# One-hot tables of a sort with the subtile as innermost index, made by one comparison

### Which function is being tuned?

```python
row, col = ei[0], ei[1]                      # src, dst
filt = silu(rbf @ Wf1 + bf1) @ Wf2 + bf2
msg = x[col] * filt
agg = segment_sum(msg, row, num_segments=N)
h = silu(agg @ Wu1 + bu1) @ Wu2 + bu2
...
e = relu((x[dst] - x[src]) @ theta_w.T + theta_b + x[src] @ phi_w.T + phi_b)
out = segment_max(e, dst, num_segments=N)
```

### What was edited?

The tables' two inner indices change places: subtile `g` is innermost, so the entries of one value for the four subtiles stand side by side. A list `iota_g` holds each value four times, the parts are copied to bf16, and one `tensor_tensor` comparison makes all four tables of a part, in place of four `tensor_scalar` comparisons. TensorE and the look-up on VectorE read one subtile's table with a step of four elements. In placing, the parts are copied twice, since `earlier` still takes the f32 ones.

```diff
--- before.py
+++ after.py
@@ -130,7 +130,6 @@
 
 
         iota_f = sb("iota_f", [P, LO])
-        iota_b = sb("iota_b", [P, LO], BF16)
         row_id = sb("row_id", [P, 2])
         ident = sb("ident", [P, P])
         ident_b = sb("ident_b", [P, P], BF16)
@@ -181,8 +180,10 @@
         parts = sb("parts", [P, 2, 2, SUB])
         msg_hot = sb("msg_hot", [P, KC * TE])
         msg = msg_hot[:, :].rearrange("p (c e) -> p c e", c=KC)
-        hot_hi = msg_hot[:, :].bitcast(BF16).rearrange("p (s g k) -> p s g k", s=2, g=SUB)
-        hot_lo = sb("hot_lo", [P, 2, SUB, LO], BF16)
+        hot_hi = msg_hot[:, :].bitcast(BF16).rearrange("p (s k g) -> p s k g", s=2, g=SUB)
+        hot_lo = sb("hot_lo", [P, 2, LO, SUB], BF16)
+        iota_g = sb("iota_g", [P, LO, SUB], BF16)
+        part_b = sb("part_b", [P, 2, 2, SUB], BF16)
         high_row = sb("high_row", [P, 2, TE], BF16)
         hot_hi_t = sb("hot_hi_t", [P, 2, 2, TE], BF16)
         acc_earlier = sb("acc_earlier", [P, 2 * SUB * D])
@@ -587,8 +588,8 @@
             def add_counts(s, last_sem):
                 for g in range(SUB):
                     for c in range(2):
-                        mm = pe.matmul(tab_bank[0:min(P, HI - c * P), c * LO:(c + 1) * LO], hot_hi[:, s, g, c * P:min((c + 1) * P, HI)],
-                                       hot_lo[:, s, g, :], start=False, stop=(g == SUB - 1 and c == 1),
+                        mm = pe.matmul(tab_bank[0:min(P, HI - c * P), c * LO:(c + 1) * LO], hot_hi[:, s, c * P:min((c + 1) * P, HI), g],
+                                       hot_lo[:, s, :, g], start=False, stop=(g == SUB - 1 and c == 1),
                                        skip_group_check=True)
                 mm.then_inc(last_sem, 1)
 
@@ -664,7 +665,7 @@
                             pe.matmul(to, hot, tab_hi[:, s, c * LO:(c + 1) * LO], start=(c == 0), stop=False)
                             pe.matmul(to, hot, tab_lo[:, s, c * LO:(c + 1) * LO], start=False, stop=False)
                         for e in range(g + 1):
-                            mm = pe.matmul(to, earlier[:, s, e, g * P:(g + 1) * P], hot_lo[:, s, e, :],
+                            mm = pe.matmul(to, earlier[:, s, e, g * P:(g + 1) * P], hot_lo[:, s, :, e],
                                            start=False, stop=(e == g))
                         if g % 2:
                             mm.then_inc(so["looked_up"], 1)
@@ -987,7 +988,7 @@
             dve.memset(zeros_b[:, :], 0.0).then_inc(s_const_v, 1)
             dve.memset(same_row[:, 0, 0:1], 0.0).then_inc(s_const_v, 1)
             dve.wait_ge(s_const, 8)
-            dve.tensor_copy(iota_b[:, :], iota_f[:, :]).then_inc(s_const_v, 1)
+            dve.tensor_copy(iota_g[:, :, :], iota_f[:, :].rearrange("p (k a) -> p k a", a=1).to_broadcast([P, LO, SUB])).then_inc(s_const_v, 1)
             dve.tensor_copy(ident_b[:, :], ident[:, :]).then_inc(s_const_v, 1)
             dve.tensor_copy(before_b[:, :], before[:, :]).then_inc(s_const_v, 1)
             dve.wait_ge(s_key_in, 16 * 10)
@@ -1007,21 +1008,22 @@
 
                 def body(t):
                     wait(dve, so[used], t.n - 1)
-                    dve.tensor_copy(parts[:, t.slot(2), :, :], part_f[:, bass.ds(t.n, 1), :, :].rearrange(
-                        "p a c s -> p (a c) s")).then_inc(so[parts_sem], 1)
+                    at = part_f[:, bass.ds(t.n, 1), :, :].rearrange("p a c s -> p (a c) s")
+                    if parts_sem == "parts_s":
+                        dve.tensor_copy(parts[:, t.slot(2), :, :], at)
+                    dve.tensor_copy(part_b[:, t.slot(2), :, :], at).then_inc(so[parts_sem], 1)
                 return body
 
             def high_hots(t, so, parts_sem):
                 s = t.slot(2)
                 dve.wait_ge(so[parts_sem], t.n + 1)
-                for g in range(SUB):
-                    dve.tensor_scalar(hot_hi[:, s, g, 0:HI], iota_b[:, 0:HI], parts[:, s, 0, g:g + 1], None, ALU.is_equal)
+                dve.tensor_tensor(hot_hi[:, s, 0:HI, :], iota_g[:, 0:HI, :],
+                                  part_b[:, s, 0:1, :].to_broadcast([P, HI, SUB]), ALU.is_equal)
 
             def low_hots(t, so, hot_sem):
                 s = t.slot(2)
-                for g in range(SUB):
-                    mm = dve.tensor_scalar(hot_lo[:, s, g, :], iota_b[:, :], parts[:, s, 1, g:g + 1], None, ALU.is_equal)
-                mm.then_inc(so[hot_sem], 1)
+                dve.tensor_tensor(hot_lo[:, s, :, :], iota_g[:, :, :],
+                                  part_b[:, s, 1:2, :].to_broadcast([P, LO, SUB]), ALU.is_equal).then_inc(so[hot_sem], 1)
 
             def sort(a, so):
                 def count_high(t):
@@ -1102,7 +1104,7 @@
                             dve.wait_ge(so["looked_up"], 2 * t.n + g // 2 + 1)
                         mm = dve.tensor_tensor_reduce(
                             out=picked[:, g, :], in0=place_bank[g // 2][:, (g % 2) * LO:(g % 2 + 1) * LO],
-                            in1=hot_lo[:, s, g, :], scale=1.0, scalar=0.0, op0=ALU.mult, op1=ALU.add,
+                            in1=hot_lo[:, s, :, g], scale=1.0, scalar=0.0, op0=ALU.mult, op1=ALU.add,
                             accum_out=place_f[:, s, g:g + 1])
                         if g % 2:
                             mm.then_inc(so["place_found"], 1)
```

### What did one profiled run look like?

The page is one execution under the profiler, slowest core; times in us unless marked ns, Lnnn a source line. Parts: engine busy times, 40 slices in busy tenths (PEclk is TensorE's granted clock), DMA queues, the critical chain, the costliest instruction groups (busy, mean ns, idle before and its releaser), DMA issues.

```text
span 2474.5 us, 35279 instructions
## 1 busy us (share of the span) xinstructions
PE 1911.2 (77%) x8206; PEld 1187.1 (48%) x8271; DVE 1655.3 (67%) x5641; ACT 1006.0 (41%) x2163; POOL 1542.3 (62%) x1703
## 2 busy tenths in 40 slices
PE   3699999959898898677777777747677677777675
PEld 2488888846556556322222222224444444444442
DVE  5999999968888888767777777714434443443443
ACT  0033333313434434366666666634334334334332
POOL 2067777764444443566666666547777777777774
PEclk9999999979999999899999999968788787887787
DMA  1011111145566565288888888832223333333331
GB/s 50 33 56 67 65 66 61 65 127 166 163 177 173 162 176 185 89 289 298 294 303 299 289 302 290 289 110 69 75 82 84 84 85 88 89 89 89 87 92 53
DMA packets 242131, 353.21 MB, mean 143 GB/s; under 512 B 109307, under 2 KB 167475, under 8 KB 241962
## 3 DMA queue, kind: packets, MB, share of 16 engines
q0 software_dynamic: 65856, 141.45, 18.2%
q10 hardware_dynamic: 54004, 128.11, 14.2%
q1 hardware_dynamic: 122230, 83.20, 13.1%
HBM read 210.72 MB, written 180.54 MB: 158 GB/s over the span
## 4 chain that ended last, share of the span: by engine, by line
DVE 26%; issue 21%; POOL 20%; PE 12%; ACT 9%; DMA 9%; DVEq 1%; SPq 1%; POOLq 1%; ACTq 0%
PE bank L734 7%; POOL node_x_all L502 7%; POOL out_dram L511 6%; POOL gathered_all L502 6%; DMA layer_all<-d_sorted,node_i 4%; ACT node_x_all L929 4%; DMA out_dram<-node_x_all 4%; ACT layer_all L931 3%; DVE layer_all L1278 3%; DVE msg_hot L1018 3%; DVE hot_lo L1023 3%; DVE picked L1103 3%; DVE pay_t L1118 2%; DVE gathered_all L1191 2%; PE bank L745 2%
## 5 line engine op out<-in xcount | busy, mean ns | idle before, releaser
L539 POOL DMA_INDIRECT layer_all<-d_sorted,node_i x392 | 391.3, 998 | 192.9 <-issue 106.3
L502 POOL DMA_INDIRECT gathered_all<-in_x_dram,ends_i x196 | 196.9, 1004 | 248.6 <-DVE ends_i L1140 196.0
L1363 DVE TENSOR_TENSOR_SCAN layer_all<-same_row,layer_all 128x512 f32<-128x512 f32 x98 | 125.6, 1283 | 284.4 <-ACT layer_all L977 284.4
L929 ACT ACTIVATE node_x_all<-bank,neg,inv 128x256 f32<-128x256 f32 x392 | 224.7, 573 | 207.8 <-DVE neg L1309 207.8
L502 POOL DMA_INDIRECT node_x_all<-x_tab,ends_i x196 | 251.6, 1283 | 59.7 <-issue 58.5
L773 PE MATMUL bank<-layer_all,ident 128*128 128x512 f32 x392 | 202.0, 639 | 73.6 <-DVE layer_all L1278 73.5
L494 POOL DMA_INDIRECT sorted<-pay_t,place_i x196 | 193.1, 985 | 87.3 <-issue 80.8
L502 POOL DMA_INDIRECT gathered_all<-x_tab,ends_i x196 | 188.6, 962 | 92.2 <-issue 63.5
L511 POOL DMA_INDIRECT out_dram<-layer_all,tail_i x196 | 199.8, 1019 | 73.0 <-issue 57.9
L931 ACT ACTIVATE layer_all<-bank,neg,inv 128x256 f32<-128x256 f32 x392 | 225.9, 576 | 0.0
L769 PE MATMUL bank<-node_x_all,ident 128*128 128x512 f32 x392 | 202.7, 599 | 18.3 <-DVE bn_tmp L1245 12.7
(11 more groups left out here) (183 smaller groups left out, 3964.2 us busy)
## 6 DMA issues: line engine op xcount, KB each, us to landing
node_x_all<-in_x_dram SPq DMA_DIRECT2D x97, 512.0 KB, 5.4
x_tab<-layer_all ACTq DMA_DIRECT2D x97, 512.0 KB, 3.3
out_dram<-node_x_all ACTq DMA_DIRECT2D x97, 512.0 KB, 5.9
edge<-sorted SPq DMA_DIRECT2D x49, 520.0 KB, 4.3
d_sorted<-layer_all ACTq DMA_DIRECT2D x49, 512.0 KB, 4.8
layer_all<-d_sorted,node_i POOLq DMA_INDIRECT x392
sorted<-pay_t,place_i POOLq DMA_INDIRECT x196, 2.5
gathered_all<-in_x_dram,ends_i POOLq DMA_INDIRECT x196
```

What stands on the lines that cost most here:

```text
L502: pool.indirect_dma_start(out=to[:, g, :], out_offset=None, in_=table, in_offset=bass.IndirectOffsetOnAxis(ap=idx[g], axis=0)).then_inc(do ...
L539: pool.indirect_dma_start(out=node_d[0:rows, s, j, :], out_offset=None, in_=d_sorted, in_offset=bass.IndirectOffsetOnAxis(ap=node_i[0:rows ...
L929: act.activation(node_x[0:rows, s, j, :], z(j, rows), ACT.Identity, scale=inv[0:rows, s, 1, j:j + 1], bias=neg[0:rows, s, 1, j:j + 1])
```

### How long did it take before?

| what | value |
|---|---|
| median of 3 runs | 2476.68 us (2470.63 to 2478.74) |
| the profiled execution's own time | 2476.25 us |
| span of its profile | 2474.5 us |
| granted TensorE clock, mean over the span | 0.913 |
| busy: TensorE / VectorE / GpSimd / ScalarE | 77% / 67% / 62% / 41% |
| DVE, share of the chain that ended last | 26% |

### Did it help?

Change in run time: +4.5%.

| what | before | after |
|---|---|---|
| median | 2477.27 us (4 runs) | 2587.24 us (2585.36 to 2589.28, 4 runs) |
| ratio | | 1.0454, 95% interval 1.0437 to 1.0471 |
| span of the profiled execution | 2474.5 us | 2583.6 us |
| granted TensorE clock, mean | 0.913 | 0.917 |

The account below looks back on a forecast made before the run. VectorE was taken to bound counting, with VectorE and TensorE both nearly full in placing. The sum was 2476.7 - 7 (placing begins earlier) - 5 (within placing) = 2464 us, range 2449 to 2500.

Parts of the forecast that it names:

- TensorE's products with the tables in the new layout kept their pace: Counting and placing: TensorE's products reading the tables with a step of four elements cost no more, 0 us in the sum.
- the danger: Placing: at half rate, a tile's 18 TensorE products would cost about 2 us on a nearly full engine; held less likely.
- The rate of the comparison: VectorE, both stretches: 16-bit packed comparisons run at twice the f32 rate, 0.60 + 0.46 us plus the copy, about 1.15 us a tile.
- The feared other side: Either stretch: comparison at the f32 rate, 1.20 + 0.92 us a tile, 0.6 more, some 55 us in all, about 2532 us.
- Counting 0.43 us a tile shorter: Counting, bound by VectorE: a tile falls from 1.58 to about 1.15 us, so counting ends some 20 us earlier.
- Placing begins about 7 us earlier, held by a load: Between counting and placing: GpSimd's attribute rows wait for their load at 110.43 us, so placing begins about 7 us earlier, not 20.
- 0.1 us a tile gained within placing: Placing, 49 tiles with VectorE and TensorE both nearly full: 0.1 us less a tile, 5 us in all.

### Why was the prediction wrong?

The prediction was 2464 us, a gain of about 12 us; measured were 2587 us, a loss of 110.

**The main cause.** The 18 matmuls of a placing tile that stream the low one-hot table, and the eight of a counting tile, take about 0.225 us each in place of 0.11, because their moving operand is now read with a step of four 16-bit elements. In placing that is about 101 us of the 110; most of the rest is counting, after which placing began 6.7 us later. With the low table alone in the new layout the kernel took 2589.27 us, ratio 1.0459 to before; with the high table alone, 0.9988; with the low table's step cut from four elements to two, 1.0003.

**The step that failed** is the one where TensorE's products with the tables in the new layout kept their pace. The prediction named the danger, that reading with a step of four elements halves the pace, and priced it rightly, about 2 us a placing tile (2.1 measured). But it called this less likely, put it at nothing in the sum, and ended the range at 2500. None of the rows that it rested on showed a 16-bit moving operand read with a step, so "less likely" had no measured ground. And it knew the exposure: TensorE was busy 400 of the 413 us of placing, so 2 us a tile, about 100 us in all, had little idle time to hide in.

The Trainium skill, "SBUF — State Buffer", in its specifications, gives 16-byte lines and says that two hits on a line are enough for full bandwidth. By that rule a step of 8 bytes, two 16-bit elements to a line, would have been free. Here it was not: 0.225 against 0.11 us. Four to a line (the step of 4 bytes) ran at 0.113 us. The measurement decides; whether lines are the mechanism no run here shows.

**The rate of the comparison**, one instruction for all four tables of a part, was estimated rightly as twice that of an f32 operation that takes 1.20 us for 1024 elements. The 1024 elements of the low tables cost VectorE 0.61 us and the 784 of the high ones 0.47 to 0.51, against estimates of 0.60 and 0.46. The feared other side, the comparison at the f32 rate and about 2532 us in all (its 0.6 us in each of 98 tiles come to 59 us rather than 55), did not happen. The Trainium skill, "VectorE: DVE Perf Modes", in the section on what auto-detection checks, has this operation at twice the rate when every tensor is 16-bit with step one; the 0.61 us agree with it.

**Counting 0.43 us a tile shorter**, 1.15 us in place of 1.58: it became longer, 1.84 us, because TensorE's eight products, 1.8 us together, now pace it. VectorE itself has work for 1.24 us of that, not far from the forecast, and waits 0.60 us for the products.

**Placing begins about 7 us earlier, held by a load.** In the changed kernel it began 6.7 us later, so this was not put to the test there. With the high table alone in the new layout it was: counting ended 8.9 us earlier and placing began 6.0 us earlier. The size was about right, but the gate named was the wrong one, so the size was luck: the prediction took the load of the edge attributes (landing at 110.4 us in the kernel before, at 109.9 in this one), and TensorE waited for that of the filter weights, which landed about 1 us later, at 110.8 us.

**0.1 us a tile gained within placing** was too much: in the kernel with the high table alone in the new layout VectorE had less to do, TensorE was still busy 402 of 408 us, and placing took 406.6 us against 403.4. With two engines both near 97% of a stage, relief of one brought nothing. So the gain of 12 us is not borne out either: without the slow products, the kernel with the high table alone took 2 us less than the kernel before the change, within the noise, and the one with a step of two in the low table 1 us more. Both tables at a cheap step in one kernel were not tried.

### What carries over to other kernels?

A layout that makes the writer's operation fast must be costed at every reader too: count the matmuls that stream the tensor, and ask what each costs if its step halves the pace. Where a second engine is as full as the one relieved, the most to be gained is its slack, and the most to be lost is the reader's whole cost; such a bet belongs in the sum or in the range. Here a pair of subtiles side by side (a step of two) kept the matmuls' pace, 0.113 us, but gained nothing in time, since TensorE bounds the stage.

### What did the runs show of the hardware?

- A matmul with a 128x256 16-bit moving operand was issued every 0.11 us with a packed operand, 0.113 with a step of two elements and 0.225 with a step of four, at a granted clock of 0.99 to 1.00 in placing (the higher of its two levels, 2.4 GHz).
- Early in counting, from 39.1 to 41.7 us, after TensorE had waited 2 to 3 us for tables, the granted clock was 0.50 (the lower level, 1.2 GHz). There packed products (in the kernel with the high table alone in the new layout) were issued every 0.21 us, and those with a step of four (in the one with the low table alone) every 0.23. So the step of four kept nearly the same pace at either level, and its cost showed almost only at the higher one. This is one short stretch of each trace; no run was made for it.
- Weights read with a step of four elements did not slow the products: eight with such weights and a packed moving operand took 1.04 us, as before the change. Their loads, which overlap the products, did last longer, 138 ns in the median against 112 before.
- VectorE's read of the same strided table as second operand of the look-up's multiply and sum, whose other operand is f32, did not slow it: 417 ns each after, 414 ns before.
